# One-hot blocks of the repeated edges in operations of four columns in place of sixteen

## The diff under test

An operation that wrote 128 x 2048 elements is replaced by four that write 128 x 512 elements each; the low and the high digit take turns. The values written, the buffers and their ring, and the products stay as they were. TensorE waits for all eight operations of a block. The other caller of `one_hot`, in the sort, keeps its size.

```diff
+PARTS = PER_STEP // SIDE
...
-def one_hot(v, out, digits, values):
+def one_hot(v, out, digits, values, sides=PER_STEP // SIDE):
 
-    shape = [P, PER_STEP // SIDE, P, SIDE]
+    shape = [P, sides, P, SIDE]
     each = digits.rearrange("p (g c) -> p g c", c=SIDE)[:, :, None, :].to_broadcast(shape)
     return v.tensor_tensor(out, each, values[:, None, :, :].to_broadcast(shape), ALU.is_equal)
...
                         if b >= 2:
                             dve.wait_ge(hot_used, b - 1)
-                        cols = slice(b * PER_STEP, (b + 1) * PER_STEP)
-                        one_hot(v, low_hot[b % 2][:, :, :, :], repeat_low[:, cols], values[:, :, :]).then_inc(hot_made, 1)
-                        one_hot(v, high_hot[b % 2][:, :, :, :], repeat_high[:, cols], values[:, :, :]).then_inc(hot_made, 1)
+                        for part in range(PARTS):
+                            cols = slice(b * PER_STEP + part * SIDE, b * PER_STEP + (part + 1) * SIDE)
+                            one_hot(v, low_hot[b % 2][:, part:part + 1, :, :], repeat_low[:, cols], values[:, :, :], 1).then_inc(hot_made, 1)
+                            one_hot(v, high_hot[b % 2][:, part:part + 1, :, :], repeat_high[:, cols], values[:, :, :], 1).then_inc(hot_made, 1)
...
-                        pe.wait_ge(hot_made, 2 * b + 2)
+                        pe.wait_ge(hot_made, 2 * PARTS * (b + 1))
```

## The program it belongs to

```python
src = jnp.concatenate([edge_index[0], loops])
dst = jnp.concatenate([edge_index[1], loops])
...
e = jax.nn.leaky_relu(a_src[src] + a_dst[dst], negative_slope=0.2)
e_max = jax.ops.segment_max(e, dst, num_segments=M)
ee = jnp.exp(e - e_max[dst])
denom = jax.ops.segment_sum(ee, dst, num_segments=M)
alpha = ee / (denom[dst] + 1e-16)
msg = h[src] * alpha[:, :, None]
agg = jax.ops.segment_sum(msg, dst, num_segments=M).reshape(M, HEADS * NUM_EXPERTS) + b_gat
```

## Where the time went without the edit

| | |
|---|---|
| time, median of 3 | 6622.98 us (6619.03 to 6625.79) |
| the profiled execution | 6612.92 us, span 6611.1 us |
| PE, DVE, POOL busy | 5530.4, 5067.8, 4362.3 us |
| one-hots for low digits, DVE, x168 | 205.6 us, mean 1224 ns |
| their products, PE, x2688 | 337.5 us |
| row gathers, POOL, x512 | 550.6 us, mean 1075 ns |

### Profiler output for the unedited kernel

The page is one execution under the profiler, slowest core; times in us unless marked ns, Lnnn a source line. Parts: engine busy times, 40 slices in busy tenths (PEclk is TensorE's granted clock), DMA queues, the critical chain, the costliest instruction groups (busy, mean ns, idle before and its releaser), DMA issues. The chain is left out here.

```text
span 6611.1 us, 62397 instructions
## 1 busy us (share of the span) xinstructions
PE 5530.4 (84%) x16500; PEld 2239.1 (34%) x16500; DVE 5067.8 (77%) x5317; ACT 3212.6 (49%) x5160; POOL 4362.3 (66%) x1714
## 2 busy tenths in 40 slices
PE   6888788788788888887887867998788978879896
PEld 2222222222222222222222213444566634434343
DVE  4888888888888888888888897998776644420788
ACT  5667667666666676666666651222100122222222
POOL 4888888888888888888888880000377777747000
PEclk8788787887887887887877868999789999989998
DMA  4434434344344444444344435111210122213398
GB/s 92 103 93 100 102 93 110 93 103 106 87 109 100 97 108 99 97 100 103 93 100 103 97 83 213 48 48 47 49 57 20 23 52 52 49 45 64 131 354 288
DMA packets 298311, 646.99 MB, mean 98 GB/s; under 512 B 123010, under 2 KB 137858, under 8 KB 292258
## 3 DMA queue, kind: packets, MB, share of 16 engines
q1 hardware_dynamic: 244034, 535.14, 31.8%
q10 hardware_dynamic: 20448, 76.56, 3.0%
q0 software_dynamic: 33536, 32.32, 2.5%
HBM read 240.27 MB, written 135.07 MB: 57 GB/s over the span
## 5 line engine op out<-in xcount | busy, mean ns | idle before, releaser
L856 DVE TENSOR_TENSOR_SCAN hb<-da,carry,hb 128x512 f32<-128x512 f32 x2048 | 2474.6, 1264 | 324.2 <-ACT da L1107 307.0
L768 POOL TENSOR_TENSOR hb<-delta_du_by_state,b_by_state 128x2048 f32<-128x2048 f32 x512 | 2309.9, 4532 | 180.6 <-PE psy L982 104.3
L1107 ACT ACTIVATE da<-delta_du_by_state,a_by_state 128x512 f32<-128x512 f32 x2048 | 1377.2, 685 | 621.0 <-DVE hb L856 602.2
L773 POOL TENSOR_TENSOR hb<-hb,c_by_state 128x2048 f32<-128x2048 f32 x224 | 1011.2, 4514 | 471.9 <-ACT carry L1121 471.9
L982 PE MATMUL psy<-hb,fold 128*32 128x512 f32 x4096 | 705.7, 768 | 634.8 <-DVE hb L839 554.2
L1177 POOL DMA_INDIRECT src_rows<-node_src,s_idx x512 | 550.6, 1075 | 858.5 <-DMA s_idx<-edge_src_sorted 702.8
L1233 ACT ACTIVATE e_hid<-e_up,b 128x512 f32<-128x512 f32 x512 | 350.8, 687 | 1528.5 <-PE e_up L1215 1528.4
L1215 PE MATMUL e_up<-e_xn,w 128*128 128x512 f32 x2048 | 1008.2, 619 | 57.8 <-DMA e_xn<-x_normed 40.0
L1224 PE MATMUL e_down<-e_hid,w 128*128 128x512 f32 x2048 | 966.8, 596 | 37.6 <-ACT e_hid L1233 37.6
L839 DVE TENSOR_TENSOR hb<-hb,c_spread 128x2048 f32<-128x2048 f32 x288 | 651.6, 2263 | 21.5 <-PE c_spread L964 21.1
L959 PE MATMUL psg<-xn,w_in 128*128 128x512 f32 x1024 | 574.0, 707 | 6.4 <-ACT delta_du L1071 3.7
(11 more groups left out here) (322 smaller groups left out, 6018.6 us busy)
## 6 DMA issues: line engine op xcount, KB each, us to landing
delta_du_by_state<-delta_du SPq DMA_DIRECT2D x2048, 128.0 KB, 2.4
early_expert_outputs<-e_y ACTq DMA_DIRECT2D x104, 512.0 KB, 2.6
y_in<-early_expert_outputs SPq DMA_DIRECT2D x26, 2048.0 KB, 18.7
b_by_state<-b_c_rows SPq DMA_DIRECT2D x128, 256.0 KB, 5.2
y_gates<-gates SPq DMA_DIRECT2D x32, 1024.0 KB, 13.1
x_in<-in_x SPq DMA_DIRECT2D x32, 512.0 KB, 3.6
c_by_state<-b_c_rows SPq DMA_DIRECT2D x128, 128.0 KB, 5.7
x<-in_x SPq DMA_DIRECT2D x32, 512.0 KB, 3.6
```

The costliest lines, as they stand in the source:

```text
L768: g.tensor_tensor(hb[s % 4][:, :, :], rep[d % 2][:, :, 1, :], bt[par][:, gr:gr + 1, :].to_broadcast([P, QB, T]), ALU.mult).then_inc(dbu_ma ...
L773: g.tensor_tensor(hb[s % 4][:, :, :], hb[s % 4][:, :, :], ct[par][:, gr // 2:gr // 2 + 1, :].to_broadcast([P, QB, T]), ALU.mult).then_inc( ...
L856: v.tensor_tensor_scan(hb[s % 4][:, q, :], da[DA_OF[e]][:, :], hb[s % 4][:, q, :], carry[:, QB * d + q, gr:gr + 1], ALU.mult, ALU.add).the ...
L1107: f(da[DA_OF[e]][:, :], rep[d % 2][:, q, 0, :], ACT.Exp, scale=a_rep[:, QB * d + q, gr:gr + 1]).then_inc(da_made, 1)
```

## Expected

The prediction took GpSimd's indirect DMA issues, slowed by large one-hots, to lead the stage; -55 us from faster issues and +15 us from later blocks at TensorE gave -40 us, 6583 us, range 6558 to 6618.

## Timing with the edit

The edit hardly moved the run time (-0.31%).

| | before | after |
|---|---|---|
| time, median of 7 runs each | 6622.98 us (6610.9 to 6630.97) | 6599.82 us (6592.81 to 6609.89) |
| span of the profiled execution | 6611.1 us | 6596.2 us |
| DVE busy | 5067.8 us | 5138.8 us |
| POOL busy | 4362.3 us | 4262.0 us |

The ratio of the times is 0.9969, with a 95% interval of 0.9959 to 0.998: faster by 0.3%, 23 us.

What follows compares the result with a forecast made beforehand.

Steps and rivals of the forecast that it cites:

- GpSimd leads there: From about 4780 to 5800 us, GpSimd, issuing indirect DMAs without a break, sets the pace for VectorE and TensorE.
- Why it is slowed: Beside large one-hots, a GpSimd issue goes on only at the ends of two operations: 1.96 us against 0.98 alone.
- What comes back: Row gathers and placements regain a little over half of 122 us, -65 us, with issues at 1.2 to 1.4 us.
- The fixed cost of VectorE: 1008 more one-hot operations add 0.07 to 0.09 us each, 70 to 90 us of VectorE time.
- The leaf stage cancels: In the leaf stage, the faster GpSimd and the slower VectorE cancel.
- The limit on the gain in the chunks: In the edge chunks, TensorE's 58.6 us of waiting is nearly all that can be won, cutting 65 us to about 55.
- The late blocks ahead of the chunks: Before the first edge chunk, a nearly full TensorE meets later one-hot blocks, an estimated +15 us.
- The two mis-sized terms: The gain in the chunks, put at -55 us, and the later blocks before the chunks, put at +15 us.
- the -40 us of the sum: Whole kernel: -55 us from faster GpSimd issues and +15 us from later blocks at TensorE.
- The way to the other side: GpSimd gets in no oftener; 132 blocks before the chunks, 0.4 us later each, cost up to 45 us, 6665 us; slower: 0.08.

## Review

### Why the prediction was right in direction, and too large

The main cause: while VectorE made one-hots in operations that start 1.14 us apart, an indirect DMA issue of GpSimd took 1.96 us in place of 0.98. With four operations for each it takes 1.04 us. GpSimd issues 96 row gathers in place of 36 before the first edge chunk, VectorE's waits for gathered rows fall from 106.9 to 15.1 us, and the chunks take 613.8 us in place of 660.2. Against that, the stretch before the chunks grew from 292.3 to 313.8 us. With small operations ahead of the chunks alone the kernel took 6601.71 us, a ratio of 0.997 to the kernel before as with the whole change (0.9969); with them in the chunks alone 6612.96 us, a ratio of 0.9988.

- That GpSimd leads there and is slowed by the large one-hots: right. Two kernels whose blocks came at nearly one pace show it: with one operation of 2176 elements for each one-hot the placements took 1460 ns and the chunks 639.5 us, with two operations of 1024 they took 1271 ns and 615.8 us (one run). With earlier blocks but GpSimd held up (three buffers, large operations) the kernel took 6634.88 us, more than before.
- Why it is slowed: wrong in the prediction, which had an issue go on only at the ends of two operations and be helped by finding an end four times as often. One is enough: an issue that starts behind the start of an operation ends 0.93 to 0.95 us after the start of the next. The length of an operation is not what counts, nor the number of its ends. One operation a quarter longer than before, starting every 1.40 us, cut the issue from 1.96 to 1.10 us, and the kernel's time by 0.15%; by the prediction's account its fewer ends would have made it slower. An issue of a placement takes 1.28 us from start to start alone, and beside one-hots the smallest whole number of their periods that is not less: 2 x 1.14 = 2.27, 2 x 1.20 = 2.41, 3 x 0.60 = 1.81, 4 x 0.335 = 1.34, 1 x 1.40. Old and new operation differ by luck of that division, and that the cut helped, as forecast, is luck to that extent.
- What comes back: placements and gathers were given 65 us and gave 47.8 + 25.1 = 73 us. The placements took 135.0 us in place of 182.8, the row gathers 525.5 in place of 550.6. The issue was put at 1.2 to 1.4 us and took 1.04.
- The fixed cost of VectorE, 0.07 to 0.09 us for each added operation: right, at 0.07 (four small ones take 1.34 us from start to start, the large one 1.14).
- The leaf stage cancels: right, +1.5 us. GpSimd's leaf fetches became 30.5 us faster, and that went into waits: 17.6 us for VectorE's work on the fetched rows, and 32.5 us in place of 14.6 for the placements' indices.
- The limit on the gain in the chunks, TensorE's own work: right in kind, -46.4 us measured against -55. TensorE's waits for the tails fell by 55.6 us in the chunks (56.9 to 1.3), but 10.6 us came back as waits for ScalarE's `e_hid` (14.2 to 24.8). All kernels with 64 or more gathers before the chunks have chunks of 614 to 620 us, whatever their further lead.
- The late blocks ahead of the chunks: mis-sized, +21.5 us against +15, and for a reason that was not in the sum. TensorE's waits grew by only 6.6 us; its own work grew by 14.8, as the granted clock there fell from 0.97 to 0.90. With a third buffer and the same small operations the waits were 1.6 us, the clock 0.98 and the stretch 276.3 us.
- The two mis-sized terms of 8.6 and 6.5 us make up most of the distance from the -40 us of the sum to the measured -23 us. The way to the other side, that small operations stand too close together for GpSimd to get in oftener, did not come about: it gets in at every fourth. (132 blocks at 0.4 us are 53 us, not the 45 given for that way, and 45 us on 6622.98 make 6668 us, not 6665.)

On the port, the Trainium skill says (SBUF — State Buffer, "SBUF: two separate sides") that a VectorE operation with two SBUF inputs and a GpSimd operation that reads SBUF share one port pair, which whoever starts first holds for its whole instruction. The trace agrees for one side: an issue that starts during a one-hot operation does not go on until that operation gives way to the next. It does not agree for the other. Once the issue goes on, it runs 0.94 us beside the next operation, and with 2048 elements that one keeps its 1.21 us; where the two started together, every 1.25 us, VectorE's operation of 2176 elements grew only from 1.28 to 1.33 us.

The Trainium skill also advises to keep the number of chained VectorE operations low (VectorE: DVE Perf Modes, "Rules for kernel authors"). The price is there in this case, 0.07 us for each, so the trace agrees; but the kernel with 1008 more of them is the faster one.

### What to carry to other kernels

Where GpSimd issues indirect DMAs beside a train of equal VectorE operations, compare two numbers of the timeline: the issue's start-to-start time alone (1.28 us here) and the operations' period. If the period is a little shorter than the issue, as 1.14 us was, GpSimd runs at two periods, and a cut, or even a longer operation, frees it. Two halves, 0.60 us apart, gave 6570.24 us (one run) against 6599.82 with four quarters. Then look at who leads next: here TensorE, which met later blocks, and a third buffer turned 23 us of gain into 79. Two halves with three buffers were not tried.

### What was not expected of the hardware

- A longer VectorE operation (2560 elements in place of 2048) made GpSimd's issues faster, 1.10 us against 1.96, and the kernel with it, by 0.15%.
- At a period of 1.20 us the two kinds of issue part: placements (1.28 us alone) take two periods, gathers (1.25 us alone) take one and stretch VectorE's period to 1.25. At 1.14 us both take two. Where between 1.14 and 1.20 us the gathers change over was not tried.
- Waits of TensorE for one-hots that grew from about 0.6 to about 0.95 us each, 18 of them and 6.6 us in all, came with a granted clock of 0.90 in place of 0.97 and 14.8 us more busy time for the same instructions, twice the growth of the waits. With the waits gone (three buffers, 1.6 us in all) the clock was 0.98.
